# A four-layer graph network: layers stepped by pairs of chunks instead of single chunks

**Profiler page.** How to read it: one execution, slowest core, us unless ns; L and a number is a source line. 1 busy time by engine, 2 the same in 40 slices (tenths; PEclk the granted TensorE clock), 3 DMA queues, 4 the chain that set the end, 5 groups by cost and what they waited for, 6 DMA issues and landing times.

```text
span 9930.8 us, 78917 instructions
## 1 busy us (share of the span) xinstructions
PE 7043.3 (71%) x22904; PEld 4763.7 (48%) x22904; DVE 4810.3 (48%) x7063; ACT 1964.7 (20%) x4698; POOL 6234.1 (63%) x6577
## 2 busy tenths in 40 slices
PE   0466767667378888888668888888805888888883
PEld 0355555555245555555435555555503555555552
DVE  5244444444545555555555555555543444444443
ACT  4122222222111111111210000000002333333331
POOL 6666666666656566566555666666566666666665
PEclk9766666666689888889768888888857888888886
DMA  7344333333222222222212222222213333333332
GB/s 260 68 84 87 85 85 87 87 84 86 58 51 61 57 57 61 57 57 61 51 42 51 54 54 51 52 54 54 52 31 66 80 79 79 81 80 80 80 80 49
DMA packets 1036650, 703.90 MB, mean 71 GB/s; under 512 B 598898, under 2 KB 943844, under 8 KB 1036100
## 3 DMA queue, kind: packets, MB, share of 16 engines
q1 hardware_dynamic: 808400, 481.97, 17.9%
q0 software_dynamic: 211728, 174.66, 12.4%
q10 hardware_dynamic: 16100, 42.23, 1.1%
HBM read 460.42 MB, written 237.79 MB: 70 GB/s over the span
## 4 chain that ended last, share of the span: by engine, by line
issue 28%; PE 26%; another core or an unknown queue 9%; DVE 5%; POOL 3%; ACT 3%; DMA 0%; DVEq 0%; ACTq 0%; POOLq 0%
PE pRows L800 6%; PE pOdd L800 6%; PE pRows L854 4%; POOL R L596 2%; PE pEven L842 2%; PE pOdd L842 2%; PE pT L823 2%; PE pOdd L835 2%; PE pEven L835 1%; ACT H L703 1%; DVE S L1122 1%; POOL first_rows L545 1%; DVE H L1083 1%; DVE K L1068 1%
## 5 line engine op out<-in xcount | busy, mean ns | idle before, releaser
L582 POOL DMA_INDIRECT G<-table,idx x3136 | 2961.3, 944 | 1575.4 <-issue 863.1
L582 POOL DMA_INDIRECT G<-table,e_dst x2744 | 2588.9, 943 | 1697.3 <-DVE pT L1103 843.8
L1033 DVE TENSOR_TENSOR_SCAN K<-mask_f,K,pT 48x512 f32<-48x512 bf16 x784 | 1008.1, 1286 | 2624.1 <-remote 1468.2
L854 PEld LDWEIGHTS pRows<-w,S 128*128 128x128 f32 x6272 | 1602.2, 328 | 559.2 <-issue 513.9
L854 PE MATMUL pRows<-w,S 128*128 128x48 f32 x6272 | 1458.4, 388 | 0.4 <-DVE S L1045 0.4
L800 PE MATMUL pRows<-h,K 128*128 128x343 f32 x2744 | 904.9, 481 | 324.0 <-issue 322.1
L823 PE MATMUL pT<-ident,G 128*112 128x128 f32 x3136 | 650.5, 346 | 645.8 <-DMA G<-first_rows 349.6
L800 PE MATMUL pRows<-e_all,K 128*128 128x336 f32 x2744 | 907.7, 480 | 202.7 <-issue 194.6
L800 PE MATMUL pOdd<-h,K 128*128 128x343 f32 x2744 | 896.8, 478 | 199.9 <-issue 178.3
L800 PE MATMUL pOdd<-e_all,K 128*128 128x336 f32 x2744 | 892.4, 475 | 159.9 <-issue 157.0
L823 PEld LDWEIGHTS pT<-ident,G 128*112 128x112 f32 x3136 | 546.8, 194 | 950.9 <-issue 653.6
(11 more groups left out here) (166 smaller groups left out, 6394.1 us busy)
## 6 DMA issues: line engine op xcount, KB each, us to landing
mask_f<-same_row SPq DMA_DIRECT2D x392, 256.0 KB
prefix<-O SPq DMA_DIRECT2D x392, 256.0 KB
G<-first_rows SPq DMA_DIRECT2D x784, 96.0 KB
prefix<-O SPq DMA_DIRECT2D x392, 192.0 KB
G<-table,idx POOLq DMA_INDIRECT x3136
G<-table,e_dst POOLq DMA_INDIRECT x2744
first_rows<-zeros ACTq DMA_DIRECT2D x14, 2688.0 KB
K<-in_ea_dram SPq DMA_DIRECT2D x588, 64.0 KB
```

The lines of the kernel that those rows point to most:

```text
L582: pool.indirect_dma_start(rows[:, slot, j, 0:widths[l]], None, table[l], bass.IndirectOffsetOnAxis(ap=at[:, n, j:j + 1], axis=0))\
L854: last = pe.matmul(o, s[:, :, j], (w2_0 if l == 0 else w3_3)[:, :], start=True, stop=True)
L1033: dve.tensor_tensor_scan(K[r, c.slot, :], mask_of(c, r), pT[c.slot % 2][r, :], K[r, (c.slot - 1) % RING, CHUNK - 1:CHUNK], ALU.mult, ALU.add)\
```

**Starting point.**

| | before |
|---|---|
| time, median of 3 runs | 9932.64 us (9914.94 to 9947.29) |
| time of the profiled execution | 9932.07 us |
| its span | 9930.8 us |
| TensorE matmul busy | 7043.3 us (71%), 22904 instructions |
| GpSimd busy | 6234.1 us (63%), 6577 instructions |
| VectorE busy | 4810.3 us (48%), 7063 instructions |
| ScalarE busy | 1964.7 us (20%), 4698 instructions |
| mean granted TensorE clock | 0.787 of full speed |
| DMA | 703.90 MB, 71 GB/s over the span |

**Reference program.**

```python
# layer 0: MLP on each edge, summed per target
h1 = relu(concat([h[dst], h[src], edge_attr_32]) @ W1 + b1)
x = x + segment_sum(h1 @ W2 + b2, dst)
# layer 1: softmax over the edges of a target, weighted sum, elu
a = exp(w - segment_max(w, dst)[dst]);  a = a / segment_sum(a, dst)[dst]
x = x + elu(segment_sum(h[src] * a[:, None], dst))
# layer 2: maximum over the edges of a target
e = (h[dst] - h[src]) @ theta_w.T + theta_b + (h @ phi_w.T + phi_b)[src]
x = x + where(isneginf(segment_max(e, dst)), 0, segment_max(e, dst))
# layer 3: MLP with two hidden layers, mean per target
h1 = relu(concat([h[src], h[dst], edge_attr_16]) @ W1 + b1)
x = x + h + segment_sum(relu(h1 @ W2 + b2) @ W3 + b3, dst) / max(count, 1)
```

**Patch.** All four layers go by pairs of chunks ("duos"). `pipeline` becomes `in_steps`, which counts duos; each engine waits and signals once for a duo, and copies, relus and scans of the outer layers run over both chunks at once (1024 columns instead of 512). Loads, masks and stores go by four chunks (a "half" of the ring). The wait of GpSimd before it refills a slot is asked once for two chunks. The relu of the second hidden layer writes to SBUF instead of in place in PSUM, and the lag of scan and rows in layer 3 grows by one. In the middle layers a one-hot product spans 10 node blocks instead of 14 (10 products of up to 490 columns for a made column instead of 14 of up to 343), goes into four single PSUM banks, and two made columns form a set: while TensorE sums one set the next is already marked. The first two sets of layer 1 are summed while its layer norm is still running. Blank lines and further removed lines are left out at the marks.

```diff
 WIDE = 64
 QUAD = 32
 QUADS = P // QUAD
-PICK_GROUPS = 7
+PICK_SPAN = 10
 PICK_SLOTS = (1, 3, 5, 7)
 PICK_COLUMN = TJ - 1
-PICK_AHEAD = 5
-PICK_RING = 4
...
         self.fixed = isinstance(self.n, int)
...
+    HALVES = NCH // CH
...
-    SPAN = B // PICK_GROUPS
-    HALF_SPAN = SPAN // 2
+    SPAN = PICK_SPAN
+    PICK_GROUPS = -(-B // SPAN)
...
-        pick_sum = [pRows, pOdd]
+        pick_sum = pO + [pH1[1], pH2[1]]
         pQ = [pO, [pH1[1], pH2[1]]]
         PAIRED = ((0, 4), (4, NODE_BLOCKS))
+        pT_all = pT_duo[:, :, :].rearrange("p a n -> p (a n)")
+        pH1_duo = [bank[:, :, :].rearrange("p a n -> p (a n)") for bank in (pEven, pOdd)]
+        K_duo = K[:, :, :].rearrange("p (a i) n -> p a (i n)", i=2)
+        H1_duo = H1[:, :, :].rearrange("p (a i) n -> p a (i n)", i=2)
...
+                def load_masks(half, l=l):
+                    if half >= HALVES:
                         return
...
+                def load_pick_rows(k, l=l):
+                    if k >= SETS:
                         return
-                    half = n // CH % 2
...
+                def store_half(half, l=l, rows_view=rows_view):
+                    sp.wait_ge(turned_out[l], half + 1)
+                    first = half % 2 * CH
+                    sp.dma_start(rows_view[half * CH:(half + 1) * CH, :, :].rearrange("c p w -> p c w"),
+                                 O[:, first:first + CH, 0:TJ * WIDE]).then_inc(half_stored[half % 2], 16)
+                def load_half(half, l=l):
+                    if half >= HALVES:
                         return
...
+                    slots = slice(half % 2 * CH, half % 2 * CH + CH)
+                    edges = slice(half * GROUP, (half + 1) * GROUP)
+                    done = CH // 2 * (half - 1)
+                    if half >= 2:
+                        sp.wait_ge(transposed[l], done)
+                    for i in range(CH):
+                        sp.dma_start(G[:, half % 2 * CH + i, :, 64:112], first_view[half * CH + i, :, :, :])\
+                          .then_inc(first_in[half % 2], 16)
+                    if half >= 2:
+                        sp.wait_ge(hidden1[l], done)
+                    ks = K[:, slots, :].rearrange("k c n -> k (c n)")
+                    if l == 0:
+                        sp.dma_start(ks[48:64, :], ea0_in[0:16, edges]).then_inc(ea_in[0][half % 2], 16)
+                        sp.dma_start(ks[112:128, :], ea0_in[16:32, edges]).then_inc(ea_in[0][half % 2], 16)
+                    else:
+                        sp.dma_start(ks[48:64, :], ea3_in[:, edges]).then_inc(ea_in[3][half % 2], 16)
+                    if half >= 2:
                         sp.wait_ge(scanned[l], done)
...
+                def store_half_rows(half, l=l, rows_view=rows_view):
+                    sp.wait_ge(rows_copied[l], half + 1)
+                    first = half % 2 * CH
+                    sp.dma_start(rows_view[half * CH:(half + 1) * CH, :, :].rearrange("c p w -> p c w"),
+                                 O[:, first:first + CH, 0:TJ * D]).then_inc(rows_stored[half % 2], 16)
                 if l == 2:
-                    sp.wait_ge(onehot_made[1], NP)
+                    sp.wait_ge(sets_marked[1], SETS)
                 if l in STREAMED:
-                    load_pick_rows(0)
-                pipeline(sp, [(RING, store), (0, load if l in MLP else load_streams)], TURNS, 1)
+                    if l == 2:
+                        for half in range(2):
+                            load_pick_rows(half)
+                    for half in range(2):
+                        load_masks(half)
+                    for half in range(2, 4):
+                        load_pick_rows(half)
+                    for half in range(HALVES + 1):
+                        load_pick_rows(half + 4)
+                        if half >= 1:
+                            load_masks(half + 1)
+                            store_half(half - 1)
+                else:
+                    load_half(0)
+                    for half in range(HALVES + 1):
+                        load_half(half + 1)
+                        if half:
+                            store_half_rows(half - 1)
                 if l in STREAMED:
-                    for pair in range(PAIRS):
-                        sp.wait_ge(rows_stored[pair], 16 * TURNS * (l + 1))
+                    for half in range(2):
+                        sp.wait_ge(half_stored[half], 16 * TURNS * l)
                     for a in range(QUADS - 1):
                         end_row = (NCH - 1) * CHUNK + (a + 1) * QUAD * TJ - 1
                         sp.dma_start(tail[:, a, :], prefix[l][end_row:end_row + 1, :].to_broadcast([P, WIDE]))\
                           .then_inc(tails_in, 16)
                 if l == 0:
+                    sp.wait_ge(pick_stored, 16)
+                    sp.wait_ge(scanned[0], DUOS)
+                    for half in range(2):
...
@@ -584,8 +589,13 @@
                             .then_inc(gathered[slot], 16)
                 if l == 0:
                     pool.wait_ge(places_made, 2)
...
+                def copy_src(d, l=l):
+                    act.wait_ge(transposed[l], d + 1)
+                    if d >= 4:
+                        act.wait_ge(hidden1[l], d - 3)
+                    act.activation(K_duo[0:D, d % PAIRS, :], pT_all[0:D, :], ACT.Copy).then_inc(src_copied[l], 1)
+                def relu_1(d, l=l):
+                    act.wait_ge(hidden1[l], d + 1)
                     if l == 0:
-                        act.activation(bank[:, :], bank[:, :], ACT.Relu, bias=b1_0[:, :]).then_inc(relu1[l], 1)
+                        bank = pH1_duo[d % 2]
+                        act.activation(bank, bank, ACT.Relu, bias=b1_0[:, :]).then_inc(relu1[l], 1)
                         return
...
+                def relu_2(d, l=l):
+                    act.wait_ge(hidden2[l], d + 1)
+                    if d >= 1:
+                        act.wait_ge(scanned[l], d)
+                    if d >= 2:
+                        act.wait_ge(rows_made[l], d - 1)
+                    act.activation(S_duo[:, d % 2, :], pH1_duo[1], ACT.Relu, bias=b2_3[:, :]).then_inc(relu2[l], 1)
...
+                def copy_rows(d, l=l):
+                    act.wait_ge(rows_made[l], d + 1)
+                    half = d // 2
+                    if d % 2 == 0 and half >= 2:
+                        act.wait_ge(rows_stored[half % 2], ((0 if l == 0 else TURNS) + half // 2) * 16)
+                    W = TJ * D
+                    slots = slice(2 * d % RING, 2 * d % RING + 2)
+                    last = act.activation(O[:, slots, 0:W], pO[d % 2][:, 0:2 * W].rearrange("p (a w) -> p a w", a=2), ACT.Copy)
+                    if d % 2 == 1:
+                        last.then_inc(rows_copied[l], 1)
+                if l != 2:
+                    in_steps({0: [(3, copy_rows), (0, copy_src), (1, relu_1)],
+                              1: [(0, weight_rows)],
+                              3: [(4, copy_rows), (0, copy_src), (1, relu_1), (2, relu_2)]}[l], DUOS)
                 v = l + 1
                 for q in range(NQ):
...
+            def add_picks(l, picks, g):
+                first, stop = g * SPAN, min((g + 1) * SPAN, B)
+                for i in picks:
+                    last = pe.matmul(pick_sum[i % 4][:, 0:(stop - first) * widths[l]], onehot[i % 4][:, g, :],
+                                     (h if l == 1 else hq)[:, first:stop, :].rearrange("p b d -> p (b d)"),
+                                     start=g == 0, stop=g == PICK_GROUPS - 1)
+                return last
             def sum_picks(l):
+                first_sets = 2 if l == 1 else 0
                 if l == 1:
-                    pe.wait_ge(h_made[1], NQ)
+                    pe.wait_ge(sets_marked[l], 2)
+                    for g in range(PICK_GROUPS):
+                        pe.wait_ge(h_made[1], -(-min((g + 1) * SPAN, B) // NODE_BLOCKS))
+                        last = add_picks(l, range(2 * PICKS_IN_SET), g)
+                    last.then_inc(sets_summed[l], 2)
                 else:
                     pe.wait_ge(hq_copied, 4 * NQ)
...
+                for k in range(first_sets, SETS):
+                    pe.wait_ge(sets_marked[l], k + 1)
                     for g in range(PICK_GROUPS):
...
+                        last = add_picks(l, range(k * PICKS_IN_SET, (k + 1) * PICKS_IN_SET), g)
+                    last.then_inc(sets_summed[l], 1)
...
+                def transpose_rows(d, l=l, rows_T=rows_T):
+                    half = d // 2
+                    for n in (2 * d, 2 * d + 1):
+                        pe.wait_ge(gathered[n % RING], gathered_by(l, Chunk(0, n)))
+                    if d % 2 == 0:
+                        pe.wait_ge(first_in[half % 2], ((0 if l == 0 else TURNS) + half // 2 + 1) * (16 * CH))
+                    if d >= 1:
+                        pe.wait_ge(dst_spread[l], d)
+                        pe.wait_ge(src_copied[l], d)
```

(181 more changed lines are left out.)

313 lines of the change are left out of this document (89 added, 224 removed).

**After the run.** The edit cost 3.0% of the run time.

The changed kernel takes 10224.84 us (median of 8 runs, 10197.2 to 10245.19) against 9931.81 us for the kernel before: a ratio of 1.0295, 95% interval [1.0279, 1.0311]. The profiled execution took 10249.06 us. That is 293 us more, outside the stated range and on the other side.

What follows compares the result with a forecast made beforehand. The prediction took GpSimd's gathers and a TensorE that halts now and then as the bound. From 9933 us it took 390 for the middle layers and 80 for the outer ones: 9463 us, likeliest 9460, range 8850 to 9850.

Steps and rivals of the forecast that it cites:

- Bound of the middle layers: Layers 1 and 2: 28 TensorE passes take 10.9 us a row group, 8.3 at full clock; seven gathers need 8.7 us.
- I read the crawl as instruction supply: Middle layers: TensorE's crawls come from moving larger instruction blocks, costing some 11 us in every 4.4 row groups.
- Fewer passes gain: Middle layers: 20 passes instead of 28 bring a group from 10.9 to 9.9 us, saving 390 us over both layers.
- One-hot sets made a turn ahead keep VectorE out of it: Middle layers: marking sets early keeps VectorE from limiting the 390 us gain; no separate size given.
- Outer layers, 80 us gained by fewer waits against a late mask: Layers 0 and 3: fewer waits may return a fifth of 620 us; later masks and paired ring release leave 80 net.
- The strongest case on the other side: Layers 0 and 3: late mask load and coarser hand-overs stretch chunks from 5.77 to 6.6 us, ending near 10110 us.

**Why the forecast was wrong.**

The forecast was 9460 us (8850 to 9850), with a chance of 0.82 that the kernel gets faster; the change made it 2.95% slower, 10225 us against 9932 us.

The main cause: in layers 1 and 2 TensorE's results reach the other engines late while GpSimd issues gathers without a break, and the change made those unbroken runs longer. GpSimd used to stop after 14 or 21 gathers, for about 6 us; now, with slots handed back by pairs and one step later, after 28 or 42, for 14 us. In such a run TensorE falls into a crawl, one instruction started every 1.4 us: 838 such slow starts instead of 470 in layers 1 and 2, which took 299 us more, of 317 us in all. What shows it: with a pause of GpSimd put into the changed kernel after every 21 gathers, and nothing taken out, the slow starts fell from 838 to 2, VectorE's waits for late sums from 2065 to 31 us, and the ratio to the kernel before from 1.0295 to 0.9936.

Point by point:

- Bound of the middle layers, "a TensorE that halts now and then": right as a reading. Its own work is not the bound, though: with half of its products left out the two layers still took about 2100 and 2045 us, where the gathers alone need 1710.
- "I read the crawl as instruction supply", once in so many passes and 11 us each: this is the step that failed. The crawl is no fixed price. It starts 130 to 152 TensorE instructions after GpSimd has resumed (medians of five kernels), be that 14 gathers later with products of half the width or 23 with wide ones, and it lasts until GpSimd stops: in the median it ends 0.8 us after the last gather before the change and 2.8 us after it with the change. So its length is set by how long GpSimd can run ahead, which the forecast held constant and the change raised. Crawls did become fewer, as forecast (79 for 98), but each lasted 16.0 us instead of 7.5. The sign read for instruction supply was a coincidence of rates: in the middle layers of the kernel before, the larger instruction blocks (one in about 250 TensorE instructions, about 1 us to move) were moved 88 times against 98 crawls, but a crawl started anywhere from 10 to 271 TensorE instructions after the last block. What TensorE lacks during a crawl is not shown.
- Fewer passes gain: right in direction. The wide products put alone into the kernel before gave 9836 us (ratio 0.9905), 93 us where 390 were forecast. The slow starts nearly vanished (26), as a run of 21 gathers is now over after 112 to 117 TensorE instructions instead of 131 to 150, but the stops of 6.0 us stayed.
- "One-hot sets made a turn ahead keep VectorE out of it": wrong. A set of two is handed over as one sum of about 16 us, and GpSimd's slots came back only after the scan. With the release put back behind the transpose alone, the ratio fell from 1.0295 to 1.0149, half of the loss; the share of the paired sums in the rest was not measured by itself.
- Outer layers, 80 us gained by fewer waits against a late mask: layer 0 did gain 20 us, layer 3 lost 32. There the cost was one not forecast: the scan now reads two operands in SBUF, and the gathers that overlap it take 1.8 us instead of 0.95 us. With that relu back in PSUM all gathers of layer 3 took 943 ns again, and the layer 2257 us instead of 2299. The Trainium skill ("GPSIMD Engine Reference", section 1, Specifications) states that GpSimd's SBUF interface contends with VectorE instructions that have two SBUF inputs; the trace agrees, 1133 against 943 ns for a gather in the mean of the layer.
- The strongest case on the other side was put at 10110 us, near the outcome, but in the wrong layers and by another cause; that nearness was luck.

Still open: which path holds TensorE's signals back. A landing of GpSimd's own gather can be late at the end of such a run too (1.54 us after one, 4.96 us after another), so it may not be TensorE alone. Open as well: why some late sums (8 in the changed kernel) arrive in the middle of a run, and whether it was the wait for the landing or the fills in the added pause that helped. Whether the recording of the profile has a part in it can't be told from these runs; the timed runs (10197 to 10245 us) and the profiled one (10249 us) agree.

**What to carry to other kernels.**

Where GpSimd issues gathers ahead of the rest, look at the length of its unbroken runs and not only at the sum of its work: a slot ring that was released more coarsely here gave longer runs and longer stops at the same amount of work. When an engine's result is recorded as done but its consumer starts many microseconds later with no releaser named, compare that start with what the other engines stopped doing just before. Before a price per event is carried into a forecast, check in the trace what ends the event.

**What the runs showed of the hardware.**

- In an unbroken run of gathers most of TensorE's late results reach VectorE only after the last gather of the run: 3.7 us after it in the median before the change, 5.0 us with the change (79 of 111 waits of over 3 us), 22 us after the recorded end of the product in the stall shown and 51 us in the one with half of the products. TensorE itself slows after 130 to 152 of its instructions in such a run (medians of five kernels), to one start in 1.4 us.
- Landings may be held up too: with pauses, GpSimd waited 1.54 us for its last gather after one run of 21 and 4.96 us after the next:

```profile
3901.53 3.67 POOL L596 MEMSET block_dst<- 128x2048 f32 x2 [1.54 <-DMA G<-table,e_dst]
...
3936.42 3.67 POOL L596 MEMSET block_dst<- 128x2048 f32 x2 [4.96 <-DMA G<-table,e_dst]
```

- Adding gather-free time on GpSimd after every 21 gathers (5.5 us in the median, 5.4 to 9.0 from the 10th to the 90th percentile) made the kernel 3.5% faster (1.0295 to 0.9936).
- A bf16-masked f32 scan of 128x1024 with both operands in SBUF takes 2.35 us and stretches an overlapping gather from 0.95 to 1.8 us in the mean, 3.0 us at most.
